# Three fused graph layers: the own tile copied into PSUM once instead of multiplied in at every step

**Trace summary.** One profiled execution on the slowest core, in us unless ns is written; L12 is line 12 of the kernel. 1 busy time (PEld: TensorE's weight loads), 2 busy tenths in 40 slices (PEclk: granted clock), 3 DMA queues, 4 the chain that ended last, 5 costly groups with the idle time before them and its releaser, 6 DMA issues. The chain is left out here.

```text
span 8722.9 us, 182638 instructions
## 1 busy us (share of the span) xinstructions
PE 5490.9 (63%) x31584; PEld 4343.1 (50%) x31585; DVE 5111.2 (59%) x18982; ACT 3242.2 (37%) x9436; POOL 5255.7 (60%) x5651
## 2 busy tenths in 40 slices
PE   5777721568656768888665764665333477677576
PEld 2333311458555655555555663530333466666566
DVE  7777765684468763334577985889888322122122
ACT  2555525006300872222111660024555334245145
POOL 3777725762575347777676337733666675575673
PEclk9888865779777998898777996889555699899799
DMA  0000026558555983333477994579444345355376
GB/s 13 1 1 1 1 76 208 141 158 260 162 147 151 332 268 92 93 91 93 108 156 163 290 274 119 157 202 253 133 133 132 92 132 146 88 138 150 104 196 184
DMA packets 1729197, 1230.46 MB, mean 141 GB/s; under 512 B 182370, under 2 KB 1603237, under 8 KB 1729079
## 3 DMA queue, kind: packets, MB, share of 16 engines
q1 hardware_dynamic: 1293878, 660.84, 26.4%
q0 software_dynamic: 208832, 464.95, 20.6%
q10 hardware_dynamic: 226368, 103.52, 4.1%
HBM read 686.74 MB, written 542.49 MB: 141 GB/s over the span
## 5 line engine op out<-in xcount | busy, mean ns | idle before, releaser
L1029 PE MATMUL ps<-ring,hot 128*128 x6272 | 1252.1, 370 | 1143.9 <-POOLq L949 732.0
L1029 PEld LDWEIGHTS ps<-ring,hot 128*128 128x128 f32 x6272 | 1115.8, 266 | 1280.5 <-issue 1276.1
L1207 POOL DMA_INDIRECT ring<-table,staged x1176 | 1168.6, 994 | 514.4 <-issue 305.3
L1010 DVE SCALAR_TENSOR_TENSOR acc<-acc,keep_now,ps 128x128 f32<-128x128 f32 (+1 forms) x3136 | 1075.4, 343 | 573.8 <-PE ps L1029 556.2
L1260 PE MATMUL ps<-own,ident 128*128 x4704 | 1015.3, 300 | 590.3 <-DVE hot L1234 527.2
L969 POOL DMA_INDIRECT ring<-table,staged x1176 | 1127.9, 959 | 396.2 <-issue 293.3
L1234 DVE TENSOR_TENSOR hot<-iota,rel_dst 128x512 f32<-128x512 f32 x588 | 391.7, 691 | 1450.8 <-ACT ps L1276 590.2
L1260 PEld LDWEIGHTS ps<-own,ident 128*128 128x128 f32 x4704 | 781.3, 209 | 652.8 <-issue 651.7
L1262 PE MATMUL ps<-ring,hot 128*128 x4704 | 973.9, 291 | 0.0
L1262 PEld LDWEIGHTS ps<-ring,hot 128*128 128x128 f32 x4704 | 780.0, 208 | 0.0
L1478 POOL DMA_DIRECT2D table<-out x294 | 220.9, 751 | 877.3 <-ACT out L1738 321.6
(11 more groups left out here) (388 smaller groups left out, 13226.3 us busy)
## 6 DMA issues: line engine op xcount, KB each, us to landing
own<-table SPq DMA_DIRECT2D x392, 256.0 KB
agg<-acc SPq DMA_DIRECT2D x1176, 64.0 KB
agg<-acc ACTq DMA_DIRECT2D x1176, 64.0 KB
h<-table SPq DMA_DIRECT2D x294, 256.0 KB
agg<-agg SPq DMA_DIRECT2D x294, 256.0 KB
table<-out POOLq DMA_DIRECT2D x294, 256.0 KB
x<-x SPq DMA_DIRECT2D x196, 256.0 KB
residual<-y POOLq DMA_DIRECT2D x196, 256.0 KB
```

Of the source, the lines that this page charges most:

```text
L1010: dve.scalar_tensor_tensor(acc[:, q, 0:cols], acc[:, (q - 1) % SPT, 0:cols], keep[:, q:q + 1], k.ps[:, q % 8, 0:cols], ALU.mult, ALU.add). ...
L1029: pe.matmul(k.ps[:, q, 0:cols], hot[:, q, :], ring[:, bass.ds(places[q], cols)], start=True, stop=True).then_inc(s.step_done.sem, 1)
L1207: pool.indirect_dma_start(ring[:, q * D:(q + 1) * D], None, table, bass.IndirectOffsetOnAxis(ap=staged[:, b, q:q + 1], axis=0)).then_inc(k ...
```

**Timings so far.**

- median of 3 runs: 8726.83 us (8718.45 to 8732.42)
- profiled execution: 8724.57 us
- span of the profiled execution: 8722.9 us
- three calls of `graph_pass`: from 6857 us to the end
- busy share over the span: PE, DVE, ACT, POOL: 63%, 59%, 37%, 60%

**Reference program.**

```python
n = embeddings.shape[0]
loops = jnp.arange(n, dtype=edge_index.dtype)
src = jnp.concatenate([edge_index[0], loops])
dst = jnp.concatenate([edge_index[1], loops])
deg = jax.ops.segment_sum(jnp.ones_like(dst, dtype=embeddings.dtype), dst, num_segments=n)
deg_inv_sqrt = jnp.where(deg > 0, jax.lax.rsqrt(deg), 0.0)
norm = deg_inv_sqrt[src] * deg_inv_sqrt[dst]
x = embeddings
for l in range(W.shape[0]):
    h = x @ W[l]
    msgs = h[src] * norm[:, None]
    x = jax.ops.segment_sum(msgs, dst, num_segments=n) + b[l]
```

**Patch.**

`begin(n)` copies the group's own four tiles, unscaled, into the four banks by one ACT copy of 128x4x128 (L1305 of the new kernel). The matmul with `own` is gone from every step, and with it `own`, its block of zeros, and a third of the control numbers of PE. The constant is now added behind the scaling: ACT's `end` writes `sums`; DVE adds `sums` and `addend` into `total` (L1261), and SP stores `total`. In the first two calls ACT fills `addend` by four small activations per group (`constants`, L1296); in the third SP loads the residual straight into it. DVE's addition stands behind each half's `hot`: it adds group G-2 in the first half that reaches group G, and in all other halves it adds a spare block of zeros, so that there are 196 additions and two more at the end of a pass. The product `root_deg` is gone. In `plan_steps` some control rows of 784 numbers are replaced by rows of 196.

```diff
@@ plan_steps @@
-                    dve.memset(k.ctl_need[:, :, 3], 0)
+                    new, slot = half_row[:, 0, :], half_row[:, 1, :]
+                    c.mark(dve.tensor_tensor(new[:, 1:], group[:, 1:], group[:, 0:halves - 1], ALU.not_equal))
...
+                    for part in range(2):
+                        dve.tensor_scalar(k.ctl_need[:, :, 3 + part], slot[:, part::2], float(RING), float(GT * D),
+                                          ALU.add, ALU.mult)
...
@@ graph_pass, DVE @@
                                           ALU.is_equal).then_inc(s.onehot_ready.sem, 1)
 
+                        at = bass.ds(need[3 + half], BLOCK)
+                        dve.wait_ge(added.sem, adds + (region * 2 + half))
+                        dve.tensor_tensor(total[:, at], sums[:, at], addend[:, at], ALU.add).then_inc(added.sem, 1)
+            for g in range(GROUPS - 2, GROUPS):
+
+                dve.wait_ge(finished.sem, finished.at(g + 1))
+                dve.tensor_tensor(block_of(total, g % RING), block_of(sums, g % RING), block_of(addend, g % RING),
+                                  ALU.add).then_inc(added.sem, 1)
@@ graph_pass, PE @@
-                    slots, banks, owns = (places[n * REGION:(n + 1) * REGION] for n in range(3))
+                    slots, banks = places[:REGION], places[REGION:]
...
-                        to = flat[:, bass.ds(banks[q], D)]
-                        pe.matmul(to, k.ident[:, :], own[:, bass.ds(owns[q], D)], start=False, stop=True,
-                                  skip_group_check=True)
-                        pe.matmul(to, hot[:, region * REGION + q, :], ring[:, bass.ds(slots[q], D)], start=False,
-                                  stop=True, skip_group_check=True).then_inc(s.step_done.sem, 1)
...
+                        pe.matmul(flat[:, bass.ds(banks[q], D)], hot[:, region * REGION + q, :],
+                                  ring[:, bass.ds(slots[q], D)], start=False, stop=True,
+                                  skip_group_check=True).then_inc(s.step_done.sem, 1)
@@ graph_pass, ACT @@
+            def constants(lap, n):
+                for q in range(GT):
+                    ins = act.activation(block_of(addend, n % RING)[:, q, :], row[:, :], ACT.Copy,
+                                         scale=k.dinv_c[:, bass.ds((lap * UNROLL + n) * GT + q, 1)])
+                return ins
+
             def begin(lap, n):
 
-                landed(act, lap, n)
-                for q in range(GT):
-                    of = row[:, :] if tiles is None else seed[:, n % RING, q, :]
-                    ins = act.activation(k.ps[:, (n % 2) * GT + q, 0:D], of, ACT.Copy,
-                                         scale=k.root_deg[:, bass.ds((lap * UNROLL + n) * GT + q, 1)])
-                ins.then_inc(seeded.sem, 1)
+                r = n % RING
+                act.wait_ge(k.sp_dma[r].sem, k.sp_dma[r].at((lap * 2 + n // RING + 1) * (16 * loads)))
+                first = (n % 2) * GT
+                act.copy(k.ps[:, first:first + GT, 0:D], seed[:, r]).then_inc(seeded.sem, 1)
...
+            def turn(lap, n, more):
+                end(lap, n)
+                if more > 1:
+                    begin(lap, n + 2)
+                if more and tiles is None:
+
+                    constants(lap, n + 1)
@@ graph_pass, SP @@
-                of = rows(table, (lap * UNROLL + n) * GT, GT)
-                sp.dma_start(own[:, r * GT * D:(r + 1) * GT * D].rearrange("p (t d) -> p t d", t=GT), of
-                             ).then_inc(k.sp_dma[r].sem, 16)
...
+                sp.dma_start(seed[:, r], rows(table, at, GT)).then_inc(k.sp_dma[r].sem, 16)
                 if tiles is not None:
-                    sp.dma_start(seed[:, r], rows(tiles, (lap * UNROLL + n) * GT, GT)).then_inc(k.sp_dma[r].sem, 16)
+                    sp.dma_start(block_of(addend, r), rows(tiles, at, GT)).then_inc(k.sp_dma[r].sem, 16)
...
-                sp.wait_ge(finished.sem, finished.at(lap * UNROLL + n + 1))
+                turns = sp.value_load(k.ctl_added[0:1, bass.ds(lap * UNROLL + n, 1)], min_val=1, max_val=STEPS)
+                sp.wait_ge(added.sem, added.at(turns))
                 sp.sem_inc(k.sp_pass, 1)
-                sp.dma_start(rows(out, (lap * UNROLL + n) * GT, GT), ob[:, r]).then_inc(k.sp_second[r].sem, 16)
+                sp.dma_start(rows(out, (lap * UNROLL + n) * GT, GT), block_of(total, r)
+                             ).then_inc(k.sp_second[r].sem, 16)
```

More of the change, by code:

```diff
@@ L836, in _ @@
                     by_region = "a (m q) -> a m q"
+                    halves = STEPS // HALF
                     c.mark(dve.tensor_copy(tile_row[:, 0, :], jk[0:1, :]))
@@ L850, in _ @@
                                       tile_row[:, 1, :].rearrange(by_region, q=REGION), 512.0, None, ALU.mult)
+                    group = tile_row[:, 2, 0:halves]
                     for part in range(2):
-                        dve.tensor_scalar(k.ctl_need[:, :, 1 + part], tile_row[:, 3, part * HALF + HALF - 1::REGION],
-                                          1.0, None, ALU.add)
+                        dve.tensor_scalar(k.ctl_need[:, :, 1 + part], group[:, part::2], 1.0, None, ALU.add)
@@ L857, in _ @@
+                    c.mark(dve.tensor_scalar(part_i, group, float(RING - 2), None, ALU.add))
                     c.wait()
-                    c.mark(dve.scalar_tensor_tensor(tile_row[:, 2, :], tile_row[:, 2, :], -float(SLOTS),
-                                                    tile_row[:, 0, :], ALU.mult, ALU.add))
+                    c.mark(dve.scalar_tensor_tensor(new, group, 2.0, new, ALU.is_ge, ALU.mult))
+                    c.mark(dve.tensor_scalar(turn_i, part_i, float(-(-65536 // RING)), None, ALU.mult))
@@ L860, in _ @@
                     c.wait()
-                    c.mark(dve.tensor_scalar(tile_row[:, 2, :], tile_row[:, 2, :], float(-SLOTS), float(D), ALU.add,
-                                             ALU.mult))
+                    c.mark(dve.tensor_scalar(turn_i, turn_i, 16, None, ALU.arith_shift_right))
                     c.wait()
-                    c.mark(dve.tensor_tensor(tile_row[:, 3, 1:STEPS], tile_row[:, 2, 1:STEPS],
-                                             row[:, 0, 0:STEPS - 1], ALU.mult))
@@ new lines, in _ @@
+                    c.wait()
+                    for part in range(2):
+                        dve.tensor_scalar(k.ctl_need[:, :, 3 + part], slot[:, part::2], float(RING), float(GT * D),
+                                          ALU.add, ALU.mult)
+                    c.mark(dve.tensor_scalar(full_row[:, 0, 0:GROUPS - 2], k.ctl_last[:, 1:GROUPS - 1], 2, None,
+                                             ALU.arith_shift_right))
+                    c.wait()
+                    dve.tensor_scalar(k.ctl_added[:, 0:GROUPS - 2], full_row[:, 0, 0:GROUPS - 2], 1.0, None, ALU.add)
@@ L872, in _ @@
+                    for part in range(2):
+                        dve.memset(k.ctl_added[:, GROUPS - 2 + part:GROUPS - 1 + part], halves + 1 + part)
                 dve.wait_ge(last_in, 16)
@@ L1169, in graph_pass, with block_of @@
         hot = sb("hot", [P, HOTS, P])
-        own = sb("own", [P, (SLOTS + 1) * D])
-        seed = sb("seed", [P, RING, GT, D]) if tiles is not None else None
-        ob = sb("out", [P, RING, GT, D])
+        seed = sb("seed", [P, RING, GT, D])
+        sums, addend, total = (sb(n, [P, (RING + 1) * BLOCK]) for n in ("sums", "addend", "total"))
         staged = sb("staged", [P, 2, SLOTS], I32)
-        zeroed = ctx.enter_context(nc.semaphore(k.name("zeroed")))
         opened = ctx.enter_context(nc.semaphore(k.name("opened")))
         block = ctx.enter_context(nc.Block())
+        def block_of(buf, r):
+            return buf[:, r * BLOCK:(r + 1) * BLOCK].rearrange("p (t d) -> p t d", t=GT)
         @block.gpsimd
@@ L1215, in _ @@
         def _(dve):
-            dve.memset(own[:, SLOTS * D:], 0.0).then_inc(zeroed, 1)
+            c = Chain(k.dve_chain, dve)
+            for buf in (sums, addend):
+                c.mark(dve.memset(buf[:, RING * BLOCK:], 0.0))
+            c.wait()
+            k.dve_chain.advance(c.n)
             with dve.Fori(0, STEPS // HOTS) as it:
@@ L1220, in _ @@
                 step = dve.snap(it * HOTS)
+                adds = dve.snap(it * (HOTS // HALF) + added.base)
                 for region in range(2):
@@ L1223, in _ @@
                         k.ctl_need[0:1, bass.ds(it * 2 + region, 1), :].rearrange("a m c -> a (m c)"),
-                        engines=[dve.engine], min_val=0, max_val=STEPS,
-                        skip_runtime_bounds_check_because="worked out by plan_steps, and masked below")[1]
+                        engines=[dve.engine], min_val=0, max_val=RING * BLOCK,
+                        skip_runtime_bounds_check_because="worked out by plan_steps, waits are masked below")[1]
                     dve.wait_ge(s.tiles_ready.sem, s.tiles_ready.at(need[0] & 1023))
@@ L1294, in _ @@
```

(12 more changed lines are left out.)

38 lines of the change are left out of this document (18 added, 20 removed).

**After the run.** The kernel now needs 1.6% less time.

The changed kernel takes 8587.93 us (median of four runs, 8581.8 to 8590.46) against 8727.73 us for the kernel before on the same chip (four runs, 8718.45 to 8732.42). The ratio is 0.984, 95% interval 0.9823 to 0.9857: faster by 140 us. The forecast was 8565 us, 162 us faster.

The account below looks back on a forecast made before the run. POOL's gathers were taken to bound stage A, dependences through PSUM stage B. Passes 1 and 2 at -53.5 us each, pass 3 at -47.5 and -7 for mutual shortening gave about -162, so 8565 us, range 8500 to 8650.

Parts of the forecast that it names:

- likeliest case: Whole kernel: the terms add up to about 8565 us, own range 8515 to 8610; chance 0.67.
- stage A: First part of a pass, 6857 to 7108 us: POOL's gathers set the pace; as long as before within 8 us.
- stage B: Second part of a pass, 7108 to 7483 us: set by dependences through PSUM; 375 us would become near 315.
- four signs of being wrong: Copy at 0.9 us or more, clock at 0.5, seed waits becoming gather waits throughout, or ACT's drain waiting for constants.
- (a): Rival: gathers become the bound in stage B, 275 us for 375, -100 a pass, 8425 us; chance 0.06.
- (b): Rival: PE stays at 1.2 GHz and only the copy is gained, about -32 a pass, 8640 us; chance 0.14.
- (c): Rival: pass 3 is held by its transfers and gains nothing in stage B, 8614 us; chance 0.06.
- (d): Rival: DVE's additions fight with POOL, 2.49 us each, +35 a pass, 8830 us, slower; chance 0.04.
- (e): Rival: the seed isn't what DVE waits for, so the time stays within 0.2%; chance 0.03.
- Term (3): DVE's additions at the end of a pass: the last group is added before it is stored, +1 us a pass.
- Term (2): DVE's additions in stage A: gathers starting beside them are held, +5 us a pass, bounds 0 and +20.
- term (1): DVE's additions in stage B: a region's second hot comes 0.7 us later, mostly hidden, +3 us a pass.

Follow-up runs that it names:

- e9_seedscale: Changed kernel with the seed made by four 128x128 activations, each reading a scale column, instead of one wide copy: 8702.67 us, ratio 0.9969 to before.
- e5_own2: Changed kernel with a second matmul per step put back, on a block of zeros: 8629.57 us, ratio 0.9887 to before.
- e10_b_noown: Kernel before without its own-tile matmul and nothing else changed: 8682.04 us, ratio 0.9948 to before.
- e6_load24: Changed kernel with PE's control load back at 24 numbers, 8 of them unused: 8604.0 us, ratio 0.9859 to before.
- e3_noadd: Changed kernel without DVE's additions, SP storing the scaled sums: 8588.03 us, ratio 0.9814 to before.
- e7_noconst: Changed kernel without ACT's constants in passes 1 and 2, the addend being zero there: 8564.85 us, ratio 0.9812 to before.
- e2_four: Changed kernel with DVE's control numbers packed into four instead of five: 8606.55 us, ratio 0.9837 to before.
- e1: Changed kernel with DVE's control rows 8 numbers long instead of 5, still loading 5: 8616.27 us, ratio 0.9848 to before.
- e8: Changed kernel with PE's two numbers per step packed into one, adding two register operations a step: 8611.3 us, ratio 0.9859 to before.

**Why the prediction was right, and what was mis-sized.**

The time fell into the likeliest case's own range (8515 to 8610), 23 us above its number. Signs and rivals: the copy took 0.59 us (0.56 to 0.65 forecast), PE's load 1.10 at the least, additions 0.69, the mean gather 1.016, stage A grew by 2 us, stage B of pass 1 took 325 us at 0.73 (315 at 0.7 to 0.8). Of the four signs of being wrong one did appear in part: ACT's drain waits for the constants in nine and ten of some 78 groups of stage B in passes 1 and 2. None of the rivals' conditions came about: gathers end more waits but not all (a); some 30% of PE's steps in stage B run at the 2.4 GHz level, and the mean step did get shorter (b); pass 3 gained 49.5 us, though its DMA engines were busier (c); an addition takes 0.69 us, far below the 2.3 at which (d) would decide; (e) is out by the seed's worth.

The terms of the sum, for three passes, with what undoing each measured:

| term | forecast us | measured us | from |
|---|---|---|---|
| seed copy | -110 | -105.9 | e9_seedscale |
| own matmul | -54 | -36.3, or -49.2 | e5_own2, e10_b_noown |
| PE's register load | -33 | -15.3 | e6_load24 |
| DVE's additions | +27 | +14.5 (12.5 in the passes, 2.0 at their ends) | e3_noadd |
| constants | +6 | +23.5 | e7_noconst |
| pass 3's transfers, mutual shortening | +9, -7 | not measured alone | |
| whole change | -162 | -137.4 (passes -139.9, their ends +2.5) | before and after |

**Copy.** Right in duration, and about right in how often it counts: 57 waits a pass forecast, 105.9 / 0.65 = 163 in three passes measured. A part of these are not the waits that were counted but drains held up by the constants, and pass 3 alone gives 46.

**Own matmul.** The price of a step at either level was right, the mix was not. I took from the traces the distance of successive steps without a wait between them. In stage B of the changed kernel it is 0.22 us or 0.43 us in most cases, as in the sum; before, it was 0.45 nine times in ten and 0.85 else. But only some 30% of the steps have the short one (246 of 768 behind the 29th drain of pass 1), where the sum had 56%. The clock fell to 0.73, not 0.78; 41% of these steps ran at the upper level throughout, and a part of those took 0.3 to 0.6 us all the same, for a reason that I didn't look for. So the mean step went from 0.46 to 0.49 us (forecast 0.45) to 0.37 to 0.38 (0.31), 0.10 shorter for the 0.13 in the sum. With 0.10 us and 171 waits, 36 to 49 us mean 2.1 to 2.8 steps on the path, where I took 2.5.

The rule in the Trainium skill's "TensorE: Matmul & The Clock Gate", section on HAM oscillation, that the prediction weighed (bursts with waits between them run at half rate) speaks of the right direction: the granted clock fell from 0.95 to 0.73. Taken in full it gave -9 us for three passes; 36 to 49 were measured.

**Register load.** The idle time of the earlier trace rows behind the load did go, 54 us of it. What fails is the step from PE's idle time to the kernel's time. The wait was put down to the load because it ended last; the one it hid, `hot` from DVE, was not far behind, and once the load was shorter PE waited for that. e6 says 15 us of my 33.

**Additions.** About half the forecast. Term (3), +1 at the end of a pass, came out at 0.7. Term (2) had 5 us a pass for gathers held in stage A, where 1 us a pass was lost; the additions double the number of gathers that start beside DVE's work there (248 in three passes, 129 in e3_noadd), but each is held about half as long (1.10 us against 1.24), so the mean stays. What they do cost lies in stage B, for which term (1) had 3. The prediction took the Trainium skill's "SBUF — State Buffer", section "Who interferes with whom", to put term (2) at 0. The same section says that an operation with two inputs in SBUF contends with a GpSimd instruction that reads SBUF, and a gather's row numbers (`staged`) lie there, so it doesn't exclude the hold, which the traces show.

**Constants.** This is the term that was outside its bounds: 12 us a pass, for +3 with bounds 0 and +10. I argued with the mean group, 4.2 us, against ACT's 3.1. But ACT's waits aren't at the mean: groups have different numbers of steps, and in those with few the constants stand between PE's last step and the drain. Nine and ten late drains, at most 1.27 us of constants in front of each, make 11.4 and 12.7 us at the most; 11.1 and 12.4 were measured. That nearly all of the 1.27 us counts in each of them, and nothing elsewhere, is what these numbers suggest; I didn't show it drain by drain.

**Transfers of pass 3.** Forecast +9. Without constants pass 3 (564.9 us) is 3.6 us longer than passes 1 and 2 (561.3, 561.4); before it was 3.9 shorter than their mean. That suggests 3.6 to 7.5 us for the transfers, but it is no measurement: passes of equal work differ by up to 5 us, and the first two differed by 12.0 before. The share of the DMA engines did rise to the 0.94 that I worked out for a window of 62 us; over all of stage B it was 0.81.

```profile
8400.00:8462.00 62.00, 43.21 (x224) 38.51 (x224) 35.01 (x55) 29.41 (x85) 48.37 (x48) 0.75 0.94 262
8462.00:8524.00 62.00, 40.26 (x200) 35.55 (x200) 32.94 (x52) 27.68 (x80) 48.25 (x49) 0.72 0.91 256
```

The measured terms sum to -119.5 us, or -132.4 with the own matmul taken from the side of before, for -137.4 in all. The rest, 18 or 5 us, isn't assigned: what an edit is worth depends on the others being there (the own matmul's 36 and 49 are the same edit), and the sum of single undoings need not give the whole. In short, two gains (own matmul and load) were sized too large by 23 to 35 us together and the copy's by 4, one cost too small by 18, one too large by 13. The two errors in the costs nearly cancel, so part of the closeness of the number is luck.

No kernel tried that computes the whole result was clearly faster than the changed one: e2_four's ratio, 0.9837, can't be told from 0.984.

**What to carry to other kernels.**

In a ring of dependences, price an edit by how often the releaser of a wait is the edited instruction, and then look at what the waiter would have waited for next: the seed's 171 waits paid nearly in full (four fifths of it in the pass without constants), the register load's 63 by less than half. Work put behind a critical instruction on its engine isn't hidden by the engine's mean slack but by the slack of the shortest cycle; count the cycles that are shorter than the engine's work in them (nine or ten of some 78 here, for 11 to 12 us a pass). Where a wide copy can take the place of several activations with a per-partition scale, both the count (0.88 to 0.59 us for four) and the scale column (1.24 to 0.88) pay.

**What the runs showed of the hardware.**

- A register load of 16 numbers takes 1.10 us at the least, of 24 numbers 1.61, of 8 numbers 0.59, of four 0.34. One of five numbers took 0.59 us at the least and 1.19 in the median when its rows were 20 bytes apart, and 0.59 in the median with rows 32 bytes apart (e1). I had not expected a dependence on where the row starts.
- An ACT copy from SBUF into PSUM, 128x512 over four banks, takes 0.59 us; four plain activations of 128x128 take 0.88, four with a scale column 1.24.
- The granted clock followed the amount of work in bursts that wait for each other: 0.95 to 0.73 in stage B when one of two matmuls per step went, 0.62 in the kernel before without it, back to 0.98 with a second matmul. A step of one f32 matmul took 0.22 us or 0.43, according to the level, one of two matmuls 0.45 or 0.85. A halved step does take half the time at the same level; since it ran at the lower level more often, the mean went from 0.46 to 0.49 us down to 0.37 to 0.38 only.
- Two more register operations ahead of each matmul took the fast step from 0.22 to 0.25 to 0.28 us and left the slow one at 0.43 (e8).
- A gather that starts while a VectorE operation with two inputs in SBUF runs (`hot`, `total`) is held: 1.09 to 1.27 us in the mean of a stage, 1.48 at the most, where all others take 0.945 in the mean. The VectorE operation keeps its 0.69 us.
